# A decoder on one core: eight error tiles in a quantiser's ring, its squares and sums two positions later, its next chunk scaled two positions ahead

### Which function is being tuned?

```python
def mse_quant_dequant(w):                      # QMAX = 15, SHRINKS = linspace(0.4, 1.0, 16)
    wb = w.reshape(O, I // 64, 64)
    amax = jnp.max(jnp.abs(wb), axis=-1, keepdims=True)
    base = jnp.maximum(amax, 1e-08) / QMAX
    for s in SHRINKS:
        scale = base * s
        deq = jnp.clip(jnp.round(wb / scale), -QMAX, QMAX) * scale
        err = jnp.sum((deq - wb) ** 2, axis=-1, keepdims=True)
        upd = err < best_err
        best_err, best_scale = jnp.where(upd, err, best_err), jnp.where(upd, scale, best_scale)
    return (jnp.clip(jnp.round(wb / best_scale), -QMAX, QMAX) * best_scale).reshape(O, I)
...
h = jnp.maximum(turbo_linear(x, w_fc), 0.0)
return turbo_linear(h * h, w_proj)             # turbo_linear(x, w) = x @ mse_quant_dequant(w).T
```

### Which lines change?

`RING = 8` error tiles in place of three: trial u waits for the sum of trial u - 8. `LAG = 2`: the squares stand at position u + 5 in place of u + 3, the sums at u + 6 in place of u + 4, `after` at 22 to 25 in place of 20 to 23. `LEAD = 2`: for every chunk but a stage's first, `before` stands two positions earlier, at the last two positions of the chunk before. SP's store of a chunk, and with it the load of the chunk after next, moves in kv from slot 4 to slot 6 of eight, in mh from slot 2 to slot 3 of four, in fs from slots 32 and 64 to 38 and 70. In mh ScalarE gets one more position at its end. GpSimd's and TensorE's instructions stand in the same order as before.

```diff
+LAG = 2
+RING = 8
+LEAD = 2
...
-            self.d = [sb(n(f"d{k}"), wide, F32, ctx) for k in range(3 if self.mixed else 2)]
+            self.d = [sb(n(f"d{k}"), wide, F32, ctx) for k in range(RING if self.mixed else 2)]
...
-            return self.d[(16 * i + s) % 3 if self.mixed else s % 2][:]
+            return self.d[(16 * i + s) % RING if self.mixed else s % 2][:]
...
-                u = 16 * i + s - 3
+                u = 16 * i + s - RING
...
-                if s % 8 == 4 and 1 <= s // 8 <= NC:
+                if s % 8 == 6 and 1 <= s // 8 <= NC:
                     i = s // 8 - 1
                     qz.store(i)
...
-                if n % 4 == 2 and 0 <= n // 4 - 1 < NC:
+                if n % 4 == 3 and 0 <= n // 4 - 1 < NC:
                     i = n // 4 - 1
                     qz.store(i)
...
+            for at in range(4 * NT, 16 * NC + 3 + LAG):
+                squares(at)
...
             for i in range(NC):
-                if 0 <= at - 16 * i - 3 < 16:
-                    qz.square(i, at - 16 * i - 3)
+                if 0 <= at - 16 * i - 3 - LAG < 16:
+                    qz.square(i, at - 16 * i - 3 - LAG)
...
                 for i in range(NC):
                     k = at - 16 * i
-                    if k in (0, 1):
-                        qz.before(i, (k,))
+                    if k + LEAD * (i > 0) in (0, 1):
+                        qz.before(i, (k + LEAD * (i > 0),))
                     if 0 <= k - 2 < 16 and k - 2 in qz.on_dve:
                         qz.dve_unit(i, k - 2)
-                    if 0 <= k - 4 < 16:
-                        qz.sum_up(i, k - 4)
-                    if 20 <= k < 24:
-                        qz.after(i, (k - 20,))
+                    if 0 <= k - 4 - LAG < 16:
+                        qz.sum_up(i, k - 4 - LAG)
+                    if 20 + LAG <= k < 24 + LAG:
+                        qz.after(i, (k - 20 - LAG,))
```

More of the change, by code:

```diff
@@ L2051, in do_sp @@
                 for i in range(NC):
-                    if m == 32 * (i + 1):
+                    if m == 32 * i + 38:
                         qz.store(i)
@@ L2218, in do_act @@
                     for i in range(NC):
-                        if 0 <= quant_at(m) - 24 * i - 3 < 16:
-                            qz.square(i, quant_at(m) - 24 * i - 3)
+                        if 0 <= quant_at(m) - 24 * i - 3 - LAG < 16:
+                            qz.square(i, quant_at(m) - 24 * i - 3 - LAG)
                 if m % HC == 1 and m > HC:
@@ L2861, in do_dve @@
                         normalise(e - 1)
-                    for at in range(4 * n + 3, 16 * NC + 8):
+                    for at in range(4 * n + 3, 16 * NC + 8 + LAG):
                         quant(at)
```

### What did one profiled run look like?

One profiled execution on the slowest core, in us unless ns is written; L12 is line 12 of the kernel. 1 busy time (PEld: TensorE's weight loads), 2 busy tenths in 40 slices (PEclk: granted clock), 3 DMA queues, 4 the chain that ended last, 5 costly groups with the idle time before them and its releaser, 6 DMA issues.

```text
span 3017.7 us, 47826 instructions
## 1 busy us (share of the span) xinstructions
PE 2734.9 (91%) x15794; PEld 2442.4 (81%) x15794; DVE 2017.4 (67%) x3921; ACT 1669.3 (55%) x4244; POOL 1790.0 (59%) x2193
## 2 busy tenths in 40 slices
PE   8699999978999999997699789999999996979998
PEld 7588887857888888875599678888888885869998
DVE  5477777755887888887356456767667676864334
ACT  2265555536888888774455455555655552643222
POOL 0277777734676777665246287888898896630000
PEclk9799999987999999998799899999999998989999
DMA  6635554544433333332411321212212202532101
GB/s 213 197 113 169 155 158 150 155 152 137 129 96 113 114 103 109 108 92 84 140 51 52 127 82 64 93 44 66 78 58 64 74 30 78 178 122 77 33 28 33
DMA packets 209286, 310.76 MB, mean 103 GB/s; under 512 B 47351, under 2 KB 104739, under 8 KB 206931
## 3 DMA queue, kind: packets, MB, share of 16 engines
q1 hardware_dynamic: 209042, 307.70, 32.6%
HBM read 211.27 MB, written 96.37 MB: 102 GB/s over the span
## 4 chain that ended last, share of the span: by engine, by line
PE 49%; POOL 23%; DVE 14%; issue 7%; ACT 4%; DMA 3%; SPq 0%; POOLq 0%; ACTq 0%; DVEq 0%
PE bank L168 9%; PE bank L169 8%; PE bank L170 8%; POOL mh_quant_d L747 6%; PE bank L1621 4%; POOL mh_quant_d L741 3%; POOL mh_quant_d L743 3%; POOL mh_quant_d L745 3%; PE bank L1605 3%; PE bank L1562 3%; POOL me_rl L3171 2%; PE bank L1026 1%; PE bank L1595 1%; PE bank L2091 1%; PE bank L2092 1%
## 5 line engine op out<-in xcount | busy, mean ns | idle before, releaser
L747 POOL TENSOR_TENSOR mh_quant_d<-mh_quant_a,mh_quant_d 128x512 f32<-128x512 f32 x208 | 283.2, 1361 | 17.3
L822 ACT ACTIVATE mh_quant_d<-mh_quant_d 128x512 f32<-128x512 f32 x256 | 161.5, 631 | 229.0 <-POOL mh_quant_d L747 228.6
L725 DVE TENSOR_REDUCE mh_quant_err<-mh_quant_d 128x8 f32<-128x512 f32 x256 | 173.6, 679 | 56.5 <-ACT mh_quant_d L822 54.4
L741 POOL TENSOR_SCALAR mh_quant_d<-mh_quant_a 128x512 f32<-128x512 f32 x208 | 142.0, 683 | 87.2 <-DVE mh_quant_err L725 48.5
L2321 POOL TENSOR_TENSOR fq_var<-fq_mv,eps_ln 100x1 f32<-100x1 f32 x16 | 3.7, 230 | 315.4 <-DVE fq_mv L2264 315.4
L1605 PE MATMUL bank<-ga_eT,ga_v 128*128 128x400 f32 (+1 forms) x384 | 170.9, 527 | 10.6 <-DVE ga_zl L1792 10.6
L1562 PE MATMUL bank<-ga_xt,ga_wqh 128*128 128x400 f32 x512 | 178.4, 411 | 1.6 <-DVE ga_xt L164 1.6
L1756 ACT ACTIVATE ga_e<-ga_e,ga_nm 100x361 f32<-100x361 f32 x256 | 152.7, 596 | 42.5 <-DVE ga_nm L1851 40.4
L780 POOL TENSOR_TENSOR ga_quant_d<-ga_quant_a,ga_quant_near 128x512 f32<-128x512 f32 x128 | 165.3, 1292 | 13.4 <-DVE ga_quant_err L725 2.9
L1752 ACT ACTIVATE ga_e<-ga_e,ga_rs 100x361 f32<-100x361 f32 x256 | 152.5, 596 | 19.2 <-DVE ga_rs L1833 19.2
L1879 POOL TENSOR_TENSOR ga_qrs<-ga_qms,minus_half 100x4 f32<-100x4 f32 x64 | 68.2, 1065 | 158.9 <-DVE ga_qms L1786 158.9
(11 more groups left out here) (435 smaller groups left out, 10356.1 us busy)
## 6 DMA issues: line engine op xcount, KB each, us to landing
keys_turned<-kv_kt SPq DMA_DIRECT2D x16, 1448.0 KB, 6.0
ga_kt<-keys_turned SPq DMA_DIRECT2D x64, 362.0 KB, 3.0
ga_xt<-x_turned SPq DMA_DIRECT2D x48, 400.0 KB, 5.0
mh_xt<-x_turned SPq DMA_DIRECT2D x48, 400.0 KB, 4.7
kv_rows<-qkv SPq DMA_DIRECT2D x50, 320.0 KB, 3.4
qkv<-m_rows SPq DMA_DIRECT2D x16, 960.0 KB
raw<-x SPq DMA_DIRECT2D x64, 200.0 KB
kv_ctx<-in_ctx SPq DMA_DIRECT2D x32, 256.0 KB, 4.7
```

Source lines behind the costliest of these rows:

```text
L725: nc.vector.tensor_reduce(self.of(self.err, i)[:, s, :], self.error(i, s), AX, ALU.add).then_inc(self.summed.sem, 1)
L741: nc.gpsimd.tensor_scalar(e, a[:], 1.0 / SHRINKS[s], MAGIC, ALU.mult, ALU.add).then_inc(made.sem, 1)
L747: nc.gpsimd.tensor_tensor(e, a[:], e, ALU.subtract).then_inc(self.diff.sem, 1)
L822: nc.scalar.activation(self.error(i, s), self.error(i, s), ACT.Square).then_inc(self.squared.sem, 1)
```

### What were the times without the change?

| | before |
|---|---|
| median of 3 runs | 3014.51 us (3012.94 to 3017.65) |
| the profiled execution, its own time | 3019.52 us |
| its span in the trace | 3017.7 us, 47826 instructions |
| TensorE busy | 2734.9 us (91%) |
| VectorE busy | 2017.4 us (67%) |
| GpSimd busy | 1790.0 us (59%) |
| ScalarE busy | 1669.3 us (55%) |
| chain that ended last | TensorE 49%, GpSimd 23%, VectorE 14% |
| mean granted TensorE clock | 0.949 of full speed |

### Did it help?

Run time went down by 1.1%.

| | before | changed |
|---|---|---|
| median (lowest to highest of 4 runs) | 3013.73 us (3012.01 to 3017.65) | 2982.43 us (2979.38 to 2988.04) |
| ratio, 95% interval | | 0.9894 (0.9882 to 0.9907), 31.3 us less |
| the profiled execution | 3019.52 us | 2981.82 us, 37.7 less |

The account below looks back on a forecast made before the run. GpSimd's trials in mh, held up by waits for VectorE's sum, were taken as the bound. -48.5 + 2 + 2.5 + 1.3 + 3 = -39.7 us from 3019.52 gives 2979.8, less 5.0 for the median: 2975, range 2960 to 2998.

Parts of the forecast that it names:

- GpSimd comes first in mh, and its 48.5 us of waits for the sum go.: In mh GpSimd, not TensorE, is the bound; its waits for VectorE's sum vanish, gain 48.5 us, 2 kept back.
- Seven positions of play in place of two: In mh, eight tiles and later sums give some 21 us of play, against a longest wait of 4.6.
- Scaling ahead and later sums.: In mh, scaling two positions earlier keeps a chunk's first-trial gate from replacing the sum's wait; gain within the 48.5 us.
- Above, the loss spreads over the time in which GpSimd stood still: 3.8 us. I take 2.5.: In mh, GpSimd's trials lose more to VectorE at the shared port: between nothing and 3.8 us, 2.5 taken.
- None for L708 but the first: Sign in mh: after the change GpSimd waits for the scaled weights (L708) only the first time.
- Rival D: Slower: VectorE's two-input instructions push GpSimd's back at the port; 3021 to 3067, about 3030; chance 0.05.
- That is a tie ... nothing, at worst 1 to 2 us on VectorE, hidden.: In mh, store and reload behind the group loads need 9.3 us against 10 to 13 available; no cost counted.
- kv.: In kv, VectorE stands 4 us for chunk 3's reload; net +3 us, bounds -4.8 to +12.
- fs at 0: In fs (two chunks), TensorE and the matmul operands set the time, so the change costs or gains 0.
- The end of mh: Two sums now stand behind mh's last normalisation, between GpSimd's last instruction and TensorE's last subtraction: +1.3 us.
- Signs of it.: Profile signs, mostly in mh: sum wait below 5 us, trials about 776, trial mean 3.38 to 3.42, ScalarE's wait over 100.
- the three signs of being wrong: GpSimd's instructions growing, TensorE's slots without a gap filling the chunk, or new DMA waits ahead of L701 in mh.

Follow-up runs that it names:

- e1: Kernel before with eight error tiles alone; squares, sums, scaling and stores at their old places: 2978.46 us, ratio 0.988.
- e6: Kernel before with four error tiles in place of three and nothing else of the change: 2980.08 us, ratio 0.9887.
- e5: Kernel before with eight tiles and scaling ahead (LEAD = 2); squares, sums and stores at their old places: 2978.33 us, ratio 0.9877.
- e8: Kernel before with eight tiles, and in mh four trials of a chunk on VectorE in place of three: 2969.78 us, ratio 0.9842.
- e12: Kernel before (ring of three) with an extra two-input instruction ahead of each of VectorE's own trials: 3047.07 us, one execution.
- e9: Kernel before (ring of three) with four trials of a chunk on VectorE in mh in place of three: 2998.75 us, ratio 0.9936.
- e2: Changed kernel with SP's stores one slot earlier, slot 2 of four in mh and 5 of eight in kv: 2974.53 us, ratio 0.9864.
- e7: e2 with four trials of a chunk on VectorE in mh (2, 6, 10, 14) in place of three: 2948.30 us, ratio 0.9777.
- e11: e7 with VectorE's four trials of a chunk at 3, 7, 11, 15: 2971.09 us, ratio 0.9847.

### Why was the prediction nearly right?

- *GpSimd comes first in mh, and its 48.5 us of waits for the sum go.* Shown: no such row is left, and e1 and e6 give the gain with the ring alone. "Seven positions of play in place of two" was more than needed: e6 has one position more.
- *Scaling ahead and later sums.* The prediction gave the scaling a role (the gate that might take the place of the other). e1 shows that without it the gate costs 8.6 us, with it alone 10.2 (e5), and e8 where it costs more. "None for L708 but the first" did not come true: two such waits are left.
- *"Above, the loss spreads over the time in which GpSimd stood still: 3.8 us. I take 2.5."* This is the step that failed, in size: 11.7. It failed twice. With the waits for the sum gone and nothing else moved GpSimd's busy time grew by 6.0 (e1), over the bound of 3.8: the bound took GpSimd's idle time for ordinary time, and VectorE's own trials stood in it more than the share of time says (the forecast of e12 bears this out, the count of overlaps in part). And the moved squares, sums and scaling were given no cost at the port, where 5.7 us came with them; no run shows by which meetings. Rival D named the mechanism; its threshold, 0.19 us a trial, was not reached, with 0.06.
- *"That is a tie ... nothing, at worst 1 to 2 us on VectorE, hidden."* VectorE stood 18.0 us, 7.5 at most, and 3.2 of it reached GpSimd. The 9.3 us took loads, store and reload one after another by their medians (4.7, 2.0, 2.6). In most chunks the first load was issued 1.8 us ahead of the store, which landed in 6.3, and the reload in 2.5: 10.6. In the worst, shown above, it was 13.9. That used up the margin of 10 to 13.
- *kv.* The stall came where and as long as was worked out: reload issued at 358.20 (forecast 359.7), VectorE 3.57 us (4) at the maximum of chunk 3:

```profile
352.45 0.50 SPq L682 DMA_DIRECT2D w_fc_quantised<-kv_quant_w  x1
...
358.20 0.35 SPq L678 DMA_DIRECT2D kv_quant_w<-in_L_ffn_w_fc  x1
...
360.84 0.69 DVE L701 TENSOR_REDUCE kv_quant_base<-kv_quant_w 128x8 f32<-128x512 f32 x1 [3.57 <-DMA kv_quant_w<-in_L_ffn_w_fc]
```

  The net of kv came to +0.2, not +3; VectorE waited three times there, 6.1 us. How it divides stays open: executions with the same code in kv ended it at 668.1 and 670.6 (before, e9), at 666.2, 664.6 and 667.4 (e2, e7, e11). Terms of 3 us can't be told apart in one trace of each.
- *fs at 0* was wrong by 3.0: GpSimd's wait for the sum there fell from 31.6 to 3.0, and the stage took 255.7 and 256.0 with three tiles and 252.7 to 253.7 in every run with four or eight. The prediction did not look at that wait. (With VectorE's added instruction, e12, the stage with three tiles took 259.2.)
- *The end of mh*: +1.1 for +1.3.
- *Signs of it.* GpSimd's wait below 5: right. Output slots at 10.8 in most chunks: half right; in the eleven chunks from the fourth on, the first of the two is within 0.3 us of it in nine, the second in three, and in the other eight takes 12.0 us and more. Trials "about 776": 786.6. Trial mean "3.38 to 3.42": 3.44. "ScalarE's wait for GpSimd still over 100": wrong, 59.8, and in e1 115.4; what filled it is not shown. Of the three signs of being wrong, two came in a small form: GpSimd's instructions grew, by 0.06 us a trial, and VectorE waited for the reload ahead of L701.
- *The sum* was -39.7 and the profiles differ by 37.7: errors of +10.5 in the trials of mh against -2.8, -3.0 and -2.5 in kv, fs and untouched stages. So the sum's nearness is in part luck: a port cost too small by 9.2 and a wait behind the reload, put at nothing, against gains elsewhere that no term foresaw. The other 5.6 us of the miss are the step from a profiled execution to a median: it was 5.0 above its median before, and 0.6 below it after.

### What carries over to other kernels?

Price a wait between engines by its longest piece against the length of a position: one buffer more may be all that it takes, and further play is only worth something once another engine has become the slow one. When a wait goes, look at what the other engine did meanwhile: if it held a shared port, the waiting engine pays for part of that from then on. And price every moved instruction at the port too, not only the wait that goes. When a DMA is moved in its queue, take its landing time from its new neighbours, and find the wait that stands right behind it.

### What did the runs show of the hardware?

- An extra VectorE instruction with two inputs in SBUF costs a GpSimd that is always busy 0.27 us (48 of them, 12.9 us), a reduction of the same tile nothing (-1.3 us in all). To a GpSimd that stands waiting for sums 70.0 us of the stage it costs next to nothing in busy time (+1.4 us).
- VectorE's own trials, both instructions together, took 92.8 us before, 94.4 with the ring alone and 86.9 in the changed kernel; GpSimd's trials 703.6, 709.6 and 715.3. So between e1 and the changed kernel loss moved from one engine to the other, between before and e1 it did not. The median of one form alone misleads: L731 has 796 ns before, and as L734 799 in e1, 452 in the changed kernel and 620 in e2, with shortest times of 417, 417, 396 and 397.
- A 256 KB store behind four 400 KB loads of the same queue landed in 6.3 us (median), ahead of them in 2.0, before and in e2.
- Kernels with identical code up to mh began it up to 6 us apart (first trial at 1705.1, 1710.4 and 1711.2 in e7, e2 and e11), as much as several terms of this prediction.
